# Two graph layers on one core: a new order of the loop step, with two hops directly in front of layer 1's scores, and new ends

## The chip, the cores and the metric

The kernel runs on one core of a Trainium2 chip. The time is device time of one execution in microseconds, taken as the median of several. Engines are named as the profile names them: PE (TensorE, matrix products), ACT (ScalarE), DVE (VectorE), POOL (GpSimd) and SP (SyncE, which issues the DMAs).

## What is computed

64 graphs of 128 nodes with 256 features pass through two attention layers of eight heads. In short form:

```python
# layer 0, per graph: x [128, 256], adj [128, 128]
q, k, v = x @ Wq + bq, x @ Wk + bk, x @ Wv + bv          # 8 heads of 32
p = softmax(where(adj == 0, -inf, (q @ k.T) / sqrt(32)))  # per head
x = layernorm((p @ v) @ Wo + bo + x) * gamma + beta

# layer 1
q, k, v = x @ Wq.T + bq, x @ Wk.T + bk, x @ Wv.T + bv
p = softmax(where(adj == 0, -16384, q @ k.T))             # per head
z = v
for _ in range(4):
    z = 0.9 * (p @ z) + 0.1 * v                           # a hop
x = layernorm(x + z) * gamma + beta
```

## The kernel before

The graphs go through the kernel in 32 pairs. All data is float32; a projection splits both operands into a high and a low part in a faster format and adds three of the four products, so a projection of one half is a group of six matmuls with 256 columns each. The kinds of work on PE, each a helper that records instructions, are these:

- `queries`, `keys`, `values` and `output`: projections (lines 361 and 370), two groups each for a pair and a layer. They use the whole array (the profile prints 128\*128).
- `scores(l, p)`: line 410, 16 matmuls over 32 rows of the array each (32\*128), into the four banks `psS` that both layers share.
- `turn_probs`, `turn_hop` and `turn_x1`: transposes in groups of four (lines 423, 478 and 458), on the whole array.
- `attend(p)` (layer 0's product of probabilities and values) and `hop(j, p)` (one of layer 1's four hops): line 433, 16 matmuls that write 32 columns of the array each (128\*32). The profile counts each float32 product of `scores`, `attend` and `hop` as two rows of PE.

These three forms of the array, whole, 32\*128 and 128\*32, are what the title of the change calls tile forms.

What PE leaves in a PSUM bank is taken out by ACT (`save_v`, `save_pT`, `save_oh`, `save_x1h`, `save_hop`) or by DVE (`save_q`, `save_k`, `save_ol`, `save_x1l`, `save_y`, `add_hop`, one of the hops' `save_hop`). DVE also adds the mask to the scores (`mask_scores`, four heads at a time), ACT takes the exponentials (`exp_two`, two heads at a time), DVE the reciprocals of their sums, and POOL multiplies them in (`probabilities`). The layer normalisations are on DVE, with the root on POOL (`inverse_root`).

The order is written out by hand for each engine. A software pipeline has a step `step(t)` in which PE works on pairs t-1 to t-7 at once: projections of layer 0 for one pair, its scores a step later, layer 1 for a pair two steps older, and the four hops of three more. Of the functions `begin()`, `step(t)` and `end()`, the first and the last write out what comes before and after the loop `run(step, 7, 30)`. Every engine is strictly in its own order; semaphores tie the engines together. A call `free((saved, pair))` in PE's order is a wait until the named result has been taken out of its bank, so that the next helper may write there. Each helper also waits for its own operands. The eight PSUM banks are `psS` (four) and `F[0]` to `F[3]`; which result lies in which of the four `F` is a table:

```python
ps_q = [F[0], F[3]]
ps_k = [F[2], F[1]]
ps_v = [F[0], F[2]]
...
ps_av, ps_wo, ps_x1 = F[1], F[1], F[1]
ps_h = [F[0], F[3], F[2], F[2]]
ps_u = [F[2], F[0], F[0], F[3]]
```

SP loads the first pairs and the seven weights at the start; ACT rounds a weight to its high part (`round_w`) and DVE subtracts it to the low part (`split_w`). Until the first weight has come, PE has nothing to do.

Of the kernel before, what the change touches and what calls it, by code (L numbers as in the profile page):

```python
# [79 lines left out]
def two_layers(nc, x, x_t, adj, w, rows, cols, ident_d, out):  # L80
    ctx = ExitStack()
    with ctx:
# [21 lines left out]
        NW = 7  # L104
        w_raw = [sb(f"w_raw{i}", [128, C, D]) for i in range(4, NW)]
# [13 lines left out]
        mhalf = sb("mhalf", [128, 2])  # L119

# [5 lines left out]
        def raw(i):  # L126

            if i < 4:
# [44 lines left out]
        ps_q = [F[0], F[3]]  # L173
        ps_k = [F[2], F[1]]
        ps_v = [F[0], F[2]]
        ps_T = [[[F[3], F[3]], [F[2], F[1]]],
                [[F[0], F[3]], [F[1], F[3]]]]
# [64 lines left out]
        mh_s = sem("mhalf_done")  # L242
        fold_r = sem("folds_ready")
# [20 lines left out]
        LAST_EXP = ((2, 4), (2, 4))  # L264
# [77 lines left out]
        def _(pe):  # L342
# [180 lines left out]

            def begin():
                queries(0, 1, Pair(0))
                queries(0, 0, Pair(0))
                keys(0, 0, Pair(0))
                keys(0, 1, Pair(0))
                free((q_s[0], Pair(0)))
                values(0, 1, Pair(0))  # L530
                values(0, 0, Pair(0))
                scores(0, Pair(0))
                fold_row(0, 3, ps_fold_bo)
                free((k_s[0], Pair(0)))
                keys(0, 1, Pair(1))
                free((v_s[0], Pair(0)))
                queries(0, 0, Pair(1))
                fold_row(1, 6, ps_fold)
                queries(0, 1, Pair(1))
                fold_columns()  # L540
                keys(0, 0, Pair(1))
                free((q_s[0], Pair(1)))
                values(0, 1, Pair(1))
                pe.wait_ge(fold_s, 3)
# [4 lines left out]
                turn_probs(0, 0, 0, Pair(0))  # L549
                pe.wait_ge(fold_s, 1)  # L550
                turn_probs(0, 1, 1, Pair(0))
                free((k_s[0], Pair(1)))
                turn_probs(0, 1, 0, Pair(0))
                values(0, 0, Pair(1))
                free((pT_s[0][1][1], Pair(0)))
                attend(Pair(0))
                free((pT_s[0][1][0], Pair(0)))
                keys(0, 0, Pair(2))
                free((ol_s, Pair(0)))
                output(1, Pair(0))  # L560
                output(0, Pair(0))
                free((v_s[0], Pair(1)))
                queries(0, 0, Pair(2))
                queries(0, 1, Pair(2))
                keys(0, 1, Pair(2))
                free((q_s[0], Pair(2)))
                values(0, 1, Pair(2))
                free((y_s, Pair(0)))
                turn_x1(Pair(0))
                values(0, 0, Pair(2))  # L570
                free((pT_s[0][0][0], Pair(0)))
# [4 lines left out]
                queries(1, 0, Pair(0))  # L576
                free((k_s[0], Pair(2)))
                turn_probs(0, 1, 0, Pair(1))
                free((k_s[1], Pair(0)))
                turn_probs(0, 1, 1, Pair(1))  # L580
                free((mx[0][1][1], Pair(1)))
                scores(1, Pair(0))
                free((q_s[1], Pair(0)))
                turn_probs(0, 0, 1, Pair(1))
                free((pT_s[0][1][0], Pair(1)))
                values(1, 0, Pair(0))
                free((pT_s[0][0][1], Pair(1)))
                turn_probs(0, 0, 0, Pair(1))
                values(1, 1, Pair(0))
                free((pT_s[0][1][1], Pair(1)))  # L590
                attend(Pair(1))
                free((mx[1][1][0], Pair(0)))
                scores(0, Pair(2))
                free((ol_s, Pair(1)))
                output(1, Pair(1))
                output(0, Pair(1))
                free((v_s[1], Pair(0)))
                keys(0, 1, Pair(3))
                keys(0, 0, Pair(3))
                free((v_s[0], Pair(2)))  # L600
                queries(0, 0, Pair(3))
                queries(0, 1, Pair(3))
                free((y_s, Pair(1)))
                turn_x1(Pair(1))
                free((q_s[0], Pair(3)))
                values(0, 0, Pair(3))
                free((pT_s[0][0][0], Pair(1)))
                turn_probs(0, 0, 1, Pair(2))
                free((x1l_s, Pair(1)))
                keys(1, 1, Pair(1))  # L610
                free((pT_s[0][0][1], Pair(2)))
                queries(1, 1, Pair(1))
                queries(1, 0, Pair(1))
                keys(1, 0, Pair(1))
                free((q_s[1], Pair(1)))
                turn_probs(0, 0, 0, Pair(2))
                free((mx[0][1][1], Pair(2)))
                scores(1, Pair(1))
                free((k_s[0], Pair(3)))
                turn_probs(0, 1, 0, Pair(2))  # L620
                free((k_s[1], Pair(1)))
                turn_probs(0, 1, 1, Pair(2))
                values(0, 1, Pair(3))
                free((pT_s[0][0][0], Pair(2)))
                turn_probs(1, 0, 1, Pair(0))
                free((pT_s[0][1][1], Pair(2)))
                attend(Pair(2))
                free((pT_s[0][1][0], Pair(2)))
                values(1, 1, Pair(1))
                free((mx[1][0][0], Pair(1)))  # L630
                scores(0, Pair(3))
                free((ol_s, Pair(2)))
# [4 lines left out]
                values(1, 0, Pair(1))  # L637
                free((y_s, Pair(2)))
                turn_probs(1, 1, 0, Pair(0))
                free((pT_s[1][0][1], Pair(0)))  # L640
                turn_probs(1, 1, 1, Pair(0))
                free((pT_s[1][0][0], Pair(0)))
                queries(0, 1, Pair(4))
                queries(0, 0, Pair(4))
                free((v_s[1], Pair(1)))
                keys(0, 0, Pair(4))
                keys(0, 1, Pair(4))
                free((q_s[0], Pair(4)))
                hop(0, Pair(0))
                free((pT_s[1][1][0], Pair(0)))  # L650
                turn_x1(Pair(2))
                free((hT_s[0], Pair(0)))
                values(0, 1, Pair(4))
                free((k_s[0], Pair(4)))
                turn_hop(0, Pair(0))
                free((pT_s[1][1][1], Pair(0)))
                queries(1, 1, Pair(2))
                queries(1, 0, Pair(2))
                free((x1l_s, Pair(2)))
                keys(1, 1, Pair(2))  # L660
                keys(1, 0, Pair(2))
# [3 lines left out]
                free((mx[0][1][0], Pair(3)))  # L665
                scores(1, Pair(2))
                free((pT_s[0][0][1], Pair(3)))
                turn_probs(0, 0, 0, Pair(3))
                free((k_s[1], Pair(2)))
                turn_probs(0, 1, 1, Pair(3))  # L670
                free((z_s[0], Pair(0)))
                turn_probs(0, 1, 0, Pair(3))
                free((pT_s[0][0][0], Pair(3)))
                hop(1, Pair(0))
# [1833 lines left out]
```

## Time and profile before

| | us |
|---|---|
| median of 3 runs | 775.83 (775.48 to 776.38) |
| the profiled execution | 775.56 |
| its span, first to last instruction | 773.7 |
| PE busy | 751.8 (97%) |
| ACT busy | 667.5 (86%) |
| DVE busy | 637.0 (82%) |
| POOL busy | 547.7 (71%) |
| one step of the loop, by the distance of the layer-1 scores | 22.96 |

The profile is of one execution. A row of the timeline joins instructions of one kind that follow each other; it gives the start of the first and the span until the last one's end. Matmuls are pipelined, so the start of the next row is the better measure of how long a row held PE: the difference of two starts is used in what follows. A bracket at a row's end tells how long the engine had been idle and what released it.

### The profile page before, as it was taken

What the parts mean: (1) busy time and instruction counts of PE and PEld (TensorE: products, weight loads), DVE (VectorE), ACT (ScalarE), POOL (GpSimd) and SP (SyncE); (2) the same over time, 40 slices, a digit from 0 to 9 for tenths busy, and PEclk for the clock granted to TensorE, in tenths of its full rate; (3) what the DMA queues carried; (4) which work ended last, traced back from release to release, by engine and by line L of the source; (5) the groups of instructions that cost most, each with busy time, mean ns of one, the idle gap of its engine ahead of it and who ended that gap; (6) DMA issues with size and microseconds to landing.
All of it is one profiled execution on the core that took longest, in us unless ns stands there. A gap on an engine that the chain in (4) does not pass through costs nothing.

```text
span 773.7 us, 32608 instructions
## 1 busy us (share of the span) xinstructions
PE 751.8 (97%) x11544; PEld 705.6 (91%) x11544; DVE 637.0 (82%) x3101; ACT 667.5 (86%) x2575; POOL 547.7 (71%) x418
## 2 busy tenths in 40 slices
PE   7889999999999999999999999999999999999995
PEld 6778999999999999999999999999999999998883
DVE  5778778888888888888888888888888888899787
ACT  4788999889889889889988989988988988998782
POOL 0435767666777877777777777877777786678886
PEclk9999999999999999999999999999999999999998
DMA  7101011010111101111110111110111110010012
GB/s 242 49 25 48 23 41 31 24 29 23 51 50 50 50 19 33 51 50 51 50 30 24 50 51 50 50 40 28 36 50 51 50 49 32 10 30 3 30 44 69
DMA packets 33247, 34.14 MB, mean 44 GB/s; under 512 B 2368, under 2 KB 28864, under 8 KB 33088
## 3 DMA queue, kind: packets, MB, share of 16 engines
q1 hardware_dynamic: 33088, 32.06, 13.9%
q8 instruction: 95, 1.56, 0.9%
q14 instruction: 64, 0.52, 0.2%
HBM read 23.67 MB, written 8.39 MB: 41 GB/s over the span
## 4 chain that ended last, share of the span: by engine, by line
PE 92%; issue 3%; ACT 2%; POOL 1%; DVE 1%; DMA 0%; DVEq 0%; SPq 0%; POOLq 0%; ACTq 0%
PE psF L361 23%; PE psF L433 18%; PE psF L370 17%; PE psF L423 15%; PE psS L410 9%; PE psF L478 7%; PE psF L458 2%; ACT ex L1182 1%; PE psS L493 1%; POOL pr L2249 1%; DMA pT<-in_w 0%; ACT pT L1193 0%; POOL rstd L2262 0%; PE psF L509 0%; PE psS L501 0%
## 5 line engine op out<-in xcount | busy, mean ns | idle before, releaser
L1182 ACT ACTIVATE ex<-sm,nmax 128x128 f32<-128x128 f32 x1024 | 397.8, 396 | 2.6 <-DVE nmax L1650 2.4
L2249 POOL TENSOR_TENSOR pr<-ex,rec 128x1024 f32<-128x1024 f32 x126 | 241.1, 1914 | 126.0 <-DVE rec L1659 122.5
L1650 DVE CUSTOM_DVE_ANT_0 sm<-psS,mask 128x128 f32<-128x128 f32 x1024 | 228.2, 284 | 42.2 <-PE psS L410 42.1
L1182 ACT ACTIVATION_READ_ACCUMULATOR ex<-sm,nmax 128x1 f32 x1024 | 200.3, 196 | 0.0
L1193 ACT ACTIVATE pT<-psF 128x512 f32<-128x512 f32 x256 | 139.3, 597 | 37.9 <-PE psF L423 37.6
L423 PE MATMUL psF<-ident,pr 128*128 128x128 f32 x1024 | 138.6, 276 | 1.1 <-DVE b_col L1836 0.4
L423 PEld LDWEIGHTS psF<-ident,pr 128*128 128x128 f32 x1024 | 112.5, 141 | 10.9 <-ACT pT L1193 1.3
L361 PE MATMUL psF<-xh,w_hi 128*128 128x256 f32 x512 | 111.9, 300 | 8.8 <-DVE w_lo L1589 5.5
L361 PE MATMUL psF<-xh,w_lo 128*128 128x256 f32 x512 | 103.1, 283 | 0.0
L361 PE MATMUL psF<-xl,w_hi 128*128 128x256 f32 x512 | 102.6, 282 | 0.0
L433 PE MATMUL psF<-pT,z 128*32 128x128 f32 x2976 | 98.4, 274 | 0.4 <-DVE z L1764 0.4
L361 PEld LDWEIGHTS psF<-xh,w_hi 128*128 128x128 f32 x512 | 79.0, 191 | 15.2 <-issue 13.1
L433 PEld LDWEIGHTS psF<-pT,z 128*32 128x32 f32 x2976 | 80.2, 110 | 5.7 <-issue 1.8
L1650 DVE DVE_READ_ACCUMULATOR2_ANT nmax<- 128x1 f32 x1024 | 84.9, 83 | 0.0
L361 PEld LDWEIGHTS psF<-xh,w_lo 128*128 128x128 f32 x512 | 79.5, 191 | 0.0
L361 PEld LDWEIGHTS psF<-xl,w_hi 128*128 128x128 f32 x512 | 79.3, 190 | 0.0
L2270 POOL TENSOR_TENSOR xb<-x_in,bo_row 128x512 f32<-128x512 f32 x32 | 41.7, 1302 | 47.6 <-DVE y L1689 47.6
L410 PE MATMUL psS<-kT,qT 32*128 32x128 f32 x2048 | 75.1, 283 | 0.1
L478 PE MATMUL psF<-ident,hT 128*128 128x128 f32 x496 | 73.5, 273 | 1.0 <-ACT hT L1216 0.9
L410 PEld LDWEIGHTS psS<-kT,qT 32*128 32x128 f32 x2048 | 63.0, 186 | 10.8 <-issue 6.4
L2262 POOL TENSOR_TENSOR rstd<-ve,mhalf 128x2 f32<-128x2 f32 x63 | 47.0, 746 | 36.0 <-DVE ve L1721 35.4
L478 PEld LDWEIGHTS psF<-ident,hT 128*128 128x128 f32 x496 | 57.0, 140 | 2.2 <-ACT hT L1216 1.5
(94 smaller groups left out, 1440.5 us busy)
## 6 DMA issues: line engine op xcount, KB each, us to landing
xt_in<-in_x_t SPq DMA_DIRECT2D x32, 256.0 KB, 3.3
x_in<-in_x SPq DMA_DIRECT2D x32, 256.0 KB, 3.0
out<-o_t SPq DMA_DIRECT2D x30, 256.0 KB, 2.2
adj_in<-in_adj SPq DMA_DIRECT2D x32, 128.0 KB, 2.3
pT<-in_w SPq DMA_DIRECT2D x4, 256.0 KB, 3.9
row<-in_rows SPq DMA_DIRECT2D x1, 768.0 KB, 7.5
w_raw<-in_w SPq DMA_DIRECT2D x3, 256.0 KB, 7.7
out<-o_t SPq DMA_DIRECT2D x4, 128.0 KB, 1.8
```

Source lines behind the costliest of these rows:

```text
L361: last = nc.tensor.matmul(dst[:, c * T:(c + 1) * T], w_p[e][:, i, kc, c * 128:(c + 1) * 128], x_p[a][:, kc, :], start=(n == 0 and kc == 0) ...
L370: last = nc.tensor.matmul(dst[:, b * D:(b + 1) * D], x_p[a](kc), w_p[e][:, i, kc, :], start=(n == 0 and kc == 0), stop=(n == 2 and kc == C ...
L410: last = nc.tensor.matmul(psS[:, o:o + N], qT[l][r, c, b * N:(b + 1) * N], kT[l][r, c, b * N:(b + 1) * N], start=True, stop=True)
L423: last = nc.tensor.transpose(ps_T[l][b][c][:, g * N:(g + 1) * N], pr[l][:, b, G * c + g, :], ident[:, :])
L433: last = nc.tensor.matmul(dst[32 * g:32 * g + 32, o:o + N], src[:, b, h * HD:(h + 1) * HD], p_T[:, b, h, :], start=True, stop=True)
L478: last = nc.tensor.transpose(ps_u[j][:, o:o + 128], hT[p.parity][:, b * C + c, :], ident[:, :])
L1182: e = nc.scalar.activation(ex[l][:, b, h, :], sm[l][:, b, h, :], ACT.Exp, scale=-1.0, bias=nmax[l][:, b, h:h + 1], accum_out=tot[l][:, b, ...
L1193: nc.scalar.activation(pT[l][p.parity][:, b, G * c:G * c + G, :], ps_T[l][b][c][:, :].rearrange("p (g n) -> p g n", g=G), ACT.Copy).then_i ...
L1650: last = nc.vector.tensor_tensor_reduce(sm[l][:, b, h, :], psS[:, o:o + N], mask[p.parity][:, b, :], -1.0, BIG, ALU.add, ALU.min, nmax[l][ ...
L2249: nc.gpsimd.tensor_tensor(pr[l][:, b, :, :], ex[l][:, b, :, :], rec[l][:, b, :].unsqueeze(2).broadcast_to([128, H, N]), ALU.mult).then_inc ...
L2262: nc.gpsimd.tensor_tensor(rstd[l][:, :], ve[l][:, :], mhalf[:, :], ALU.pow).then_inc(rstd_s[l].sem, 1)
L2270: nc.gpsimd.tensor_tensor(xb[:, :, :], x_in[p.parity][:, :, :], both(bo_row[:, :, :]), ALU.add).then_inc(xb_s.sem, 1)
```

## The change

The step of every engine's order is written anew, and so are the orders before and after the loop. What is computed, and by which engine, is unchanged but for five additional products of a tile of zeros.

- In PE's step the hops 0 and 2 move from a place ahead of layer 1's projections to a place between these projections and the layer-1 scores. Behind the layer-0 scores now stand the output projections, where transposes stood. The step's form of the array then changes six times instead of seven. In the whole program it changes 218 times instead of 245.
- Hop 0 of a pair stands one step later against the pair's probabilities, and the banks `F` are dealt anew.
- ACT, DVE and POOL have new orders in the step. The loop runs from 9 to 30 instead of 7 to 30, with two more steps written out in `begin()`.
- DVE's first instruction sets a tile `zeros` to zero, and PE multiplies it with itself five times (`keep_warm(WARM)`) ahead of its first projection. The result goes to a bank that is overwritten later.
- In `begin()` the first pair's scores stand directly behind its keys, and its values come behind them.
- `LAST_EXP`, which tells after how many exponentials the last pair's halves can be divided, follows the new order of the last pair.

The core of the diff, PE's step as it reads now, with the lines that go away cut to those around the moved hops:

```diff
-        ps_q = [F[0], F[3]]
-        ps_k = [F[2], F[1]]
+        ps_q = [F[3], F[3]]
+        ps_k = [F[0], F[2]]
         ps_v = [F[0], F[2]]
...
-        ps_av, ps_wo, ps_x1 = F[1], F[1], F[1]
-        ps_h = [F[0], F[3], F[2], F[2]]
-        ps_u = [F[2], F[0], F[0], F[3]]
+        ps_av, ps_wo, ps_x1 = F[1], F[3], F[2]
+        ps_h = [F[2], F[2], F[0], F[3]]
+        ps_u = [F[2], F[3], F[3], F[1]]
...
+            def keep_warm(times):
+
+                for _ in range(times):
+                    nc.tensor.matmul(ps_fold[:, :256], zeros[:, :128], zeros[:, :256], start=True, stop=True)
+
+            pe.wait_ge(zeros_s, 1)
+            keep_warm(WARM)
...
             def step(t):
-                free((z_s[2], t - 7))
-                values(0, 0, t - 2)
-                free((mx[0][1][0], t - 3))
-                scores(1, t - 4)
...
-                hop(0, t - 5)
-                free((k_s[0], t - 1))
-                hop(2, t - 6)
-                free((z_s[3], t - 7))
-                queries(1, 0, t - 3)
-                queries(1, 1, t - 3)
...
+                keys(1, 1, t - 4)
+                free((z_s[1], t - 7))
+                queries(1, 0, t - 4)
+                queries(1, 1, t - 4)
+                free((k_s[1], t - 4))
+                hop(0, t - 6)
+                free((k_s[0], t - 2))
+                hop(2, t - 7)
+                free((mx[0][1][1], t - 3))
+                scores(1, t - 4)
+                free((hT_s[0], t - 6))
+                turn_hop(0, t - 6)
...
+                free((z_s[0], t - 6))
+                turn_probs(0, 1, 1, t - 3)
+                free((pT_s[0][0][0], t - 3))
+                turn_probs(0, 1, 0, t - 3)
+                values(0, 1, t - 2)
+                free((pT_s[0][0][1], t - 3))
+                turn_hop(2, t - 7)
+                free((pT_s[0][1][0], t - 3))
+                attend(t - 3)
+                free((pT_s[0][1][1], t - 3))
+                hop(1, t - 6)
+                free((z_s[2], t - 7))
+                hop(3, t - 7)
+                free((mx[1][0][0], t - 4))
+                scores(0, t - 2)
+                free((hT_s[3], t - 7))
+                output(0, t - 3)
+                output(1, t - 3)
...
+                turn_x1(t - 3)
...
+                free((x1l_s, t - 3))
+                keys(1, 0, t - 3)
```

The three places of the order that follow are shown as the instructions stand in a row. A row is line, operation, what it writes and reads, the shape and how many in a row; `psF` is one of the banks F, `pr` the probabilities, `pT` their transposes, `xh` and `xl` the halves of the input, `hT` a hop's result. PE in the loop before, from the end of the layer-0 values to the layer-0 scores:

```order
L370 MATMUL psF<-w_hi,xh 128x256 x2
L370 MATMUL psF<-w_lo,xh 128x256 x2
L370 MATMUL psF<-w_hi,xl 128x256 x2
L410 MATMUL psS<-kT,qT 128x128 x16
L423 MATMUL psF<-ident,pr 128x128 x12
L370 MATMUL psF<-w_hi,xh 128x256 x2
L370 MATMUL psF<-w_lo,xh 128x256 x2
L370 MATMUL psF<-w_hi,xl 128x256 x2
L433 MATMUL psF<-pT_1,z 32x128 x16
L433 MATMUL psF<-pT,v 32x128 x16
L433 MATMUL psF<-pT_0,z 32x128 x16
L410 MATMUL psS<-kT,qT 128x128 x16
```

PE in the loop now, from the last layer-1 projection to the first layer-0 values:

```order
L364 MATMUL psF<-xh,w_hi 128x256 x2
L364 MATMUL psF<-xh,w_lo 128x256 x2
L364 MATMUL psF<-xl,w_hi 128x256 x2
L436 MATMUL psF<-pT_0,v 32x128 x16
L436 MATMUL psF<-pT_1,z 32x128 x16
L413 MATMUL psS<-kT,qT 128x128 x16
L481 MATMUL psF<-ident,hT 128x128 x4
L426 MATMUL psF<-ident,pr 128x128 x8
L373 MATMUL psF<-w_hi,xh 128x256 x2
```

The layer-1 scores stood between a projection and transposes; two hops now stand between the projection and them.

ACT in the loop before, from the evictions of the layer-0 transposes on (`ex,tot` are exponentials, `oh` is attend's result, `v` the values):

```order
L1193 ACTIVATE pT<-psF 128x512 x3
L1182 ACTIVATE ex,tot<-sm,nmax 128x128 x2
L1172 ACTIVATE xh<-xt_in 128x512
L1216 ACTIVATE hT<-psF 128x512
L1201 ACTIVATE oh<-psF 128x512
L1165 ACTIVATE v<-psF 128x512
L1216 ACTIVATE hT<-psF 128x512
L1182 ACTIVATE ex,tot<-sm,nmax 128x128 x8
```

The same stretch now:

```order
L1326 ACTIVATE pT<-psF 128x512 x4
L1305 ACTIVATE xh<-xt_in 128x512
L1315 ACTIVATE ex,tot<-sm,nmax 128x128 x2
L1334 ACTIVATE oh<-psF 128x512
L1315 ACTIVATE ex,tot<-sm,nmax 128x128 x2
L1349 ACTIVATE hT<-psF 128x512 x2
L1298 ACTIVATE v<-psF 128x512
L1315 ACTIVATE ex,tot<-sm,nmax 128x128 x8
```

All four evictions now stand together, and pairs of exponentials stand on both sides of `oh`; both hops' evictions come behind it.

PE at the start before, from the last keys of pair 0 to the layer-0 scores and on:

```order
L361 MATMUL psF<-xl,w_hi 128x256 x2
L370 MATMUL psF<-w_hi,xh 128x256 x2
L370 MATMUL psF<-w_lo,xh 128x256 x2
L370 MATMUL psF<-w_hi,xl 128x256 x2
L370 MATMUL psF<-w_hi,xh 128x256 x2
L370 MATMUL psF<-w_lo,xh 128x256 x2
L370 MATMUL psF<-w_hi,xl 128x256 x2
L410 MATMUL psS<-kT,qT 128x128 x16
L509 MATMUL psF<-pT_1,spread_col 128x256 x2
```

The same place now:

```order
L364 MATMUL psF<-xl,w_hi 128x256 x2
L413 MATMUL psS<-kT,qT 128x128 x16
L512 MATMUL psF<-pT_1,spread_col 128x256 x2
L373 MATMUL psF<-w_hi,xh 128x256 x2
L373 MATMUL psF<-w_lo,xh 128x256 x2
L373 MATMUL psF<-w_hi,xl 128x256 x2
```

The two groups of values moved from ahead of the scores to behind the first of the small products that fold biases into the weights.

## Rows read from the trace of the kernel before

**Rows 1.** The page, busy time of each engine and its share of the span.

```profile
PE 751.8 (97%) x11544; PEld 705.6 (91%) x11544; DVE 637.0 (82%) x3101; ACT 667.5 (86%) x2575; POOL 547.7 (71%) x418
```

**Rows 2.** Busy time by window: stretch, its length, PE, PEld, DVE, ACT, POOL, clock.

```profile
400.06:423.02 22.96, 22.96 (x361) 21.89 (x360) 19.23 (x97) 20.56 (x81) 17.25 (x14) 1.00 0.16 43
```

**Rows 3.** Timeline of PE in that step: start us, span us, instruction, count.

```profile
399.74 0.39 PE L370 MATMUL psF<-w_hi,xl 128*128 128x256 f32 x2
400.06 1.17 PE L410 MATMUL psS<-kT,qT 32*128 32x128 f32 x32
401.17 1.53 PE L423 MATMUL psF<-ident,pr 128*128 128x128 f32 x12
402.45 0.48 PE L370 MATMUL psF<-w_hi,xh 128*128 128x256 f32 x2
...
404.23 1.06 PE L433 MATMUL psF<-pT,v 128*32 128x128 f32 x32
405.11 1.06 PE L433 MATMUL psF<-pT,z 128*32 128x128 f32 x32
406.09 1.17 PE L410 MATMUL psS<-kT,qT 32*128 32x128 f32 x32
...
412.38 1.48 PE L423 MATMUL psF<-ident,pr 128*128 128x128 f32 x12
413.61 0.49 PE L361 MATMUL psF<-xh,w_hi 128*128 128x256 f32 x2
...
416.99 1.06 PE L433 MATMUL psF<-pT,z 128*32 128x128 f32 x32
417.97 0.50 PE L361 MATMUL psF<-xh,w_hi 128*128 128x256 f32 x2
418.31 0.40 PE L361 MATMUL psF<-xh,w_lo 128*128 128x256 f32 x2
418.55 0.40 PE L361 MATMUL psF<-xl,w_hi 128*128 128x256 f32 x2
```

**Rows 4.** Timeline of PE ahead of the loop, scores with a projection behind.

```profile
65.09 1.17 PE L410 MATMUL psS<-kT,qT 32*128 32x128 f32 x32
66.19 0.50 PE L370 MATMUL psF<-w_hi,oh 128*128 128x256 f32 x2
66.53 0.40 PE L370 MATMUL psF<-w_lo,oh 128*128 128x256 f32 x2
```

**Rows 5.** The page's groups: count, busy us, mean ns of one, idle before.

```profile
L1182 ACT ACTIVATE ex<-sm,nmax 128x128 f32<-128x128 f32 x1024 | 397.8, 396 | 2.6 <-DVE nmax L1650 2.4
L2249 POOL TENSOR_TENSOR pr<-ex,rec 128x1024 f32<-128x1024 f32 x126 | 241.1, 1914 | 126.0 <-DVE rec L1659 122.5
L1650 DVE CUSTOM_DVE_ANT_0 sm<-psS,mask 128x128 f32<-128x128 f32 x1024 | 228.2, 284 | 42.2 <-PE psS L410 42.1
L1193 ACT ACTIVATE pT<-psF 128x512 f32<-128x512 f32 x256 | 139.3, 597 | 37.9 <-PE psF L423 37.6
```

**Rows 6.** Timeline of ACT in that step, the eviction behind attend.

```profile
405.36 0.60 ACT L1201 ACTIVATE oh<-psF 128x512 fp32r<-128x512 f32 x1 [0.16 <-PE psF L433]
```

**Rows 7.** Timeline of the front, PE and the third weight's split on DVE.

```profile
6.51 0.63 PE L361 MATMUL psF<-xl,w_hi 128*128 128x256 f32 x2
6.94 0.63 PE L361 MATMUL psF<-xh,w_hi 128*128 128x256 f32 x2
7.96 0.69 DVE L1589 TENSOR_TENSOR w_lo<-pT,w_hi 128x512 fp32r<-128x512 f32 x1 [1.31 <-ACT w_hi L1150]
12.06 1.17 PE L410 MATMUL psS<-kT,qT 32*128 32x128 f32 x32
50.28 0.50 PE L361 MATMUL psF<-xh,w_hi 128*128 128x256 f32 x2 [1.55 <-ACT v L1165]
59.89 1.17 PE L410 MATMUL psS<-kT,qT 32*128 32x128 f32 x32
```

**Rows 8.** Timeline of PE at the end, the last scores.

```profile
739.96 1.17 PE L410 MATMUL psS<-kT,qT 32*128 32x128 f32 x32
```

More of the change, by code:

```diff
@@ L616, in begin @@
-                turn_probs(0, 0, 0, Pair(2))
-                free((mx[0][1][1], Pair(2)))
+                free((pT_s[0][0][1], Pair(1)))
+                output(0, Pair(1))
+                output(1, Pair(1))
+                values(1, 1, Pair(0))
+                free((y_s, Pair(1)))
+                queries(0, 0, Pair(3))
+                free((v_s[0], Pair(2)))
+                keys(0, 1, Pair(3))
+                queries(0, 1, Pair(3))
+                free((v_s[1], Pair(0)))
+                turn_x1(Pair(1))
@@ L647, in begin @@
-                keys(0, 1, Pair(4))
-                free((q_s[0], Pair(4)))
[L649 to L656, printed above, removed]
+                turn_probs(1, 1, 0, Pair(0))
+                free((pT_s[0][1][1], Pair(2)))
+                values(1, 0, Pair(1))
@@ new lines, in begin @@
+                turn_probs(0, 1, 1, Pair(3))
+                free((pT_s[0][0][0], Pair(3)))
+                turn_probs(0, 1, 0, Pair(3))
+                values(0, 0, Pair(4))
+                free((pT_s[0][1][0], Pair(3)))
+                attend(Pair(3))
+                free((pT_s[0][1][1], Pair(3)))
+                hop(1, Pair(0))
+                free((mx[1][1][0], Pair(2)))
+                scores(0, Pair(4))
+                free((pT_s[0][0][1], Pair(3)))
+                output(0, Pair(3))
@@ new lines, in begin @@
+                free((z_s[2], Pair(0)))
+                hop(3, Pair(0))
+                free((mx[1][1][0], Pair(3)))
+                scores(0, Pair(5))
+                free((hT_s[3], Pair(0)))
+                output(0, Pair(4))
+                output(1, Pair(4))
+                free((hT_s[1], Pair(1)))
+                values(1, 0, Pair(3))
+                free((ol_s, Pair(4)))
+                turn_probs(1, 0, 1, Pair(2))
+                free((v_s[0], Pair(5)))
+                turn_probs(1, 1, 0, Pair(2))
@@ new lines, in begin @@
+                keys(0, 0, Pair(6))
+                keys(0, 1, Pair(6))
+                free((pT_s[1][0][0], Pair(2)))
+                turn_hop(3, Pair(0))
+                free((x1l_s, Pair(4)))
+                keys(1, 0, Pair(4))
+                keys(1, 1, Pair(4))
+                free((z_s[1], Pair(1)))
+                queries(1, 0, Pair(4))
+                queries(1, 1, Pair(4))
+                free((k_s[1], Pair(4)))
+                hop(0, Pair(2))
+                free((k_s[0], Pair(6)))
@@ new lines, in begin @@
+                scores(0, Pair(6))
+                free((hT_s[3], Pair(1)))
+                output(0, Pair(5))
+                output(1, Pair(5))
+                free((hT_s[1], Pair(2)))
+                values(1, 0, Pair(4))
+                free((ol_s, Pair(5)))
+                turn_probs(1, 0, 1, Pair(3))
+                free((v_s[0], Pair(6)))
+                turn_probs(1, 1, 0, Pair(3))
+                free((y_s, Pair(5)))
+                queries(0, 0, Pair(7))
+                queries(0, 1, Pair(7))
@@ L830, in end @@
+                keys(1, 1, Pair(27))
+                keys(1, 0, Pair(27))
+                free((z_s[1], Pair(24)))
+                queries(1, 1, Pair(27))
+                queries(1, 0, Pair(27))
+                free((k_s[1], Pair(27)))
                 hop(0, Pair(25))
@@ new lines, in end @@
+                hop(3, Pair(27))
+                free((pT_s[0][1][0], Pair(31)))
+                attend(Pair(31))
+                free((pT_s[0][1][1], Pair(31)))
+                hop(1, Pair(28))
+                free((hT_s[2], Pair(27)))
+                turn_probs(1, 1, 0, Pair(29))
+                free((hT_s[3], Pair(27)))
+                output(0, Pair(31))
+                output(1, Pair(31))
+                free((hT_s[1], Pair(28)))
+                values(1, 1, Pair(30))
+                free((ol_s, Pair(31)))
@@ L1579, in _ @@
             begin()
-            run(step, 7, 30)
+            run(step, 9, 30)
             end()
@@ L2475, in _ @@
             begin()
-            run(step, 7, 30)
+            run(step, 9, 30)
             end()
```

2076 lines of the change are left out of this document (1135 added, 941 removed).

## The prediction

> **What bounds the kernel now.** I read the busy shares first, then the stretch of one loop step, then TensorE (PE) row by row. PE has the largest share [rows 1]. In one loop step, 400.06 to 423.02 us, it is busy for the whole 22.96 us, at a granted clock of 1.00; ACT, the next, is busy for 20.56 us of them [rows 2]. No PE instruction between 103 and 630 us has an idle time beside it. So each step lasts as long as PE's stream, and a step shortens only if that stream does. Layer-1 scores mark the steps; 24 of them follow at this distance.
>
> So the question is what the stream is made of. Its rows show a plain pitch and surcharges where the kind of work changes. A projection pair starts 0.24 us after the last (418.31 to 418.55 in [rows 3]); a hop of 32 rows takes 0.88 us before another hop (404.23 to 405.11); scores take 1.11 us (400.06 to 401.17). The surcharges:
> - projection to scores: 399.74 to 400.06 is 0.32, so 0.08 over the pitch;
> - scores to transposes: twelve take 1.28 us behind scores (401.17 to 402.45) and 1.23 behind a projection (412.38 to 413.61), so 0.05 to 0.06;
> - hop to scores: 405.11 to 406.09 is 0.98, so 0.10;
> - hop to projection: the hop takes 0.98 (416.99 to 417.97) and the first pair 0.34 (417.97 to 418.31), so 0.10 + 0.10 = 0.21 with the third digit of the averages;
> - scores to projection is not in the loop of before. It stands at 65.09: the scores take 1.10 us to 66.19 and the next pair 0.34 to 66.53 [rows 4], so 0.10.
>
> **The step, part by part.** What is computed in a step stays: 14 projection groups, 2 scores, 5 hop products, 13 transpose groups. By the order of the instructions the step loses one projection-to-scores change (0.083), one scores-to-transposes (0.057) and its only hop-to-projection (0.208), together 0.348. It gains one hop-to-scores (0.104) and one scores-to-projection (0.10). Entries from transposes into projections stay five, into hops one, and transposes behind transposes (0.08 each) seven. Net -0.144 us, a step of 22.82; over 24 steps **-3.4 us**. The bounds of the one price that comes from a single place, scores to projection, are 0.06 (as to transposes) and 0.21 (as the dearest change), hence -4.4 to -0.8; I take 0.10, since [rows 4] show just this pair of kinds.
>
> The Trainium skill ("TensorEngine Tiling (Array Packing)", Tiling Modes) says that a change of the tiling mode, though not of the tile within it, drains TensorE. By that rule alone one change of seven goes, at the mean price of the seven (0.82 / 7 = 0.117), and the step term would be -2.8. The rows contradict an equal price: they run from 0.06 to 0.21.
>
> The other engines must follow a PE that no longer pauses anywhere. I laid the step out with PE dense and everyone else in the new order, an exponential instruction pair 0.77 us apart, evictions 0.50 (the spans in [rows 5] overlap by 0.1), 0.25 us from a hop's end to its eviction (404.23 and 0.88, then 405.36) [rows 6]. The tight places, in us from the start of the PE step:
> - Layer-1 keys end at 0.71, DVE saves them by 1.6, needed at 2.23; queries 2.23, saved 3.1, needed by the scores at 4.11.
> - Hop 0 ends 3.12, its DVE eviction 4.4, needed at 5.22; its transpose ends 5.71 and the add, now between two maskings, ends 6.9, needed at 7.29.
> - The last layer-0 transposes end 8.08; four evictions in a row on ACT end about 9.0, and attend wants them at 9.40.
> - Hop 3 ends 12.17; ACT gets to it at 12.4 and ends at 13.0; the output projection, which takes the same bank, wants it at 13.28.
> - The layer-0 normalisation ends 19.4 behind POOL's root, its transpose is at 19.81; the low half of x1 is ready 21.7 and used at 22.02.
> Every wait closes, with 0.1 to 0.7 us to spare once 0.1 to 0.25 us for the signal is taken off. ACT needs 20.4 us of 22.82, DVE 19.3, POOL 17.2. So I cost the new waits at nothing. What covers them is the distance on PE; if it is gone, each 0.1 us costs 2.4 us of the run. SP's order of loads and stores is the same, and its stores wait for an output that POOL now finishes earlier.
>
> **The front.** Before, PE's first pairs are 0.43 us apart (6.51 to 6.94 [rows 7]), against 0.24 later: 256 columns at 1.2 and at 2.4 GHz. Eleven such rows cost 2.2 us. Up to the second pair's layer-1 scores PE further loses some 10 us in waits, the longest 1.55 us for ACT's copy of the layer-1 values (50.28). Five products of a zero tile now run from about 1 us, when nothing else is there. Bounds of the warm-up: 0 (the clock still low at 5.5 us) and -2.2. But behind it stands DVE, which splits the third weight at 7.96 and only then saves q and k: the first scores come at 10.9 instead of 12.06.
> From there I followed the new order with the durations of [rows 5] (POOL's product 1.9 us, four masked heads 0.85 us). Pair 0's attend comes at 24.8, though pair 1's layer-0 scores are now ahead of it and 1.8 us later than before; pair 0's layer-1 scores come at 39.0. Pair 1's come at 56.2 instead of 59.89 [rows 7]: the copy of the layer-1 values is no longer asked for straight behind the outputs but three projections later. PE has 0.7 us less work ahead of that point, so the front's own gain is 3.0 us. Ends: -5 (half of the waits gone) and +1 (the late scores of pair 1 set the pace). I take **-3.0**.
>
> **The tail.** Before, the last scores start at 739.96 [rows 8] and the span ends at 773.7, 33.7 us, with 22.3 us of PE work by the prices above. The new order has 24.3 us behind its last scores and as much less ahead of them; the surcharges outside the 24 steps shrink by 0.6 us. The 33.7 us are a chain of exponentials, four hops and the statistics, with room for 2 us. **-0.6**, ends -2.6 and +2.5 (that work on the chain, and a half).
>
> Sum against the profiled run: 775.56 - 3.4 - 3.0 - 0.6 = 768.6 us. It lies 0.3 below the median of the runs, 775.83, so **769.0**.
>
> **Rivals.**
> 1. The thin waits fail a little: attend or the output projection waits 0.1 us in each step. For it: both have the least to spare, and a signal from ACT to PE can take 0.25. Against it: ACT is idle several times shortly ahead. 24 x 0.1 = 2.4: 771.4.
> 2. The front gains nothing: pair 1's scores, 1.8 us late, set the pace, or the clock stays low. 775.8 - 3.4 - 0.6 + 0 to 1: 771.8 to 772.8.
> 3. The changes of form are not cheaper: a hop in front of scores costs, with other banks and weights, what its two old neighbours did, and the scores' exit 0.21. Then the step stays at 22.9: 772 to 775.5.
> 4. **Slower.** ACT's eviction of hop 3 comes one exponential pair late (0.77 us). It has 0.3 us on PE, so the output projection, and with it the save of y, the normalisation and the next layer-1 keys, stands 0.5 us in every step. For it: ACT has 2.4 us to spare in a step, in pieces of 0.1 to 0.8, and the scores' masking waits right behind. Against it: in the new order only one such pair stands between the evictions of attend and of the hops. 24 x 0.5 - 7 = +5: 781. It decides from 0.29 us a step.
>
> **How the numbers follow.** Chances: the forecast 0.60, rival 1 0.14, rival 2 0.10, rival 3 0.06, rival 4 0.10. A measurement of this kernel can tell about 0.2%, 1.6 us, from no change: 774.3 and 777.4 are the bounds. The forecast and rivals 1 and 2 lie below but for a small part, rival 3 half: faster 0.83, same 0.07, slower 0.10. The range: the forecast's step and front with their ends give 764.5 to 773; rivals 1 and 2 lie inside, most of rival 3 up to 775 is taken in, rival 4 and the lowest corner are left out: 765 to 775.
>
> **What would show it.** A loop step of 22.80 to 22.84 us by the distance of the layer-1 scores, PE busy all through it. Scores followed by a projection: 1.10 and 0.34. Projection pairs 0.24 apart by 6 us. Pair 1's layer-1 scores near 56 us, and 33 to 35 us from the last scores to the end. I am wrong if PE shows idle time in the loop, ahead of attend or of the output projection above all; if the step is 22.9 or more; or if pair 1's layer-1 scores come after 59 us.

## The result, and the profile after

The changed kernel takes 772.67 us (median of five runs, 772.15 to 773.18) against 775.83 for the kernel before: a ratio of 0.9957, with a 95% interval of 0.9946 to 0.9968. It is faster by 3.2 us. The forecast was 6.8 us; the time lies inside the range, but more than half of the forecast gain did not come.

The page's busy line, answering [rows 1], and the window over one loop step, answering [rows 2], first:

```profile
PE 753.6 (98%) x11554; PEld 711.4 (92%) x11554; DVE 639.3 (83%) x3102; ACT 675.4 (88%) x2575; POOL 543.7 (70%) x418
```

```profile
374.43:397.28 22.85, 22.85 (x364) 21.91 (x361) 19.29 (x97) 20.91 (x81) 17.13 (x14) 1.00 0.16 43
```

PE is again busy for the whole step, at a granted clock of 1.00, and the undisturbed step is 22.85 us long (22.853 on the average) instead of 22.96. The surcharges are where the prediction put them; the timeline of PE answers [rows 3] and [rows 4] (start us, span us, instruction, count):

```profile
396.29 1.06 PE L436 MATMUL psF<-pT,z 128*32 128x128 f32 x32
397.28 1.17 PE L413 MATMUL psS<-kT,qT 32*128 32x128 f32 x32
398.38 0.66 PE L481 MATMUL psF<-ident,hT 128*128 128x128 f32 x4
...
405.34 1.17 PE L413 MATMUL psS<-kT,qT 32*128 32x128 f32 x32
406.44 0.50 PE L373 MATMUL psF<-w_hi,oh 128*128 128x256 f32 x2
406.78 0.40 PE L373 MATMUL psF<-w_lo,oh 128*128 128x256 f32 x2
```

The hop ahead of scores takes 0.99 (0.98 in [rows 3]). Scores followed by a projection take 1.10, and the first pair behind them 0.34, as in [rows 4].

The run falls into three stretches, with pair 3's layer-1 scores and those 24 steps later as marks (spans of the profiled executions, 773.7 and 771.3 us). "Held" is a_hold, an experiment below.

| stretch | before | after | change | forecast | held |
|---|---|---|---|---|---|
| start to pair 3's layer-1 scores | 101.58 | 100.17 | -1.41 | -5.6 | 98.09 |
| 24 loop steps | 551.07 | 549.23 | -1.84 | -3.4 | 548.74 |
| from there to the end | 121.05 | 121.90 | +0.85 | +2.0 | 121.97 |

The prediction gives its terms for step, front and tail; their division over these stretches is made here. The forecast of the first stretch is the -3.0 of the front and 2.6 us of PE's work, by the prices of the prediction, that the new order does behind the loop instead of ahead of it; that of the last is what remains of -7.0. So the loop gave about half of what was forecast and the front next to nothing: with 2.6 us less work ahead of its mark it is only 1.41 us earlier. Pair 1's layer-1 scores stand at 59.90, where they were at 59.89 [rows 7], and not at 56.2. PE's idle brackets up to there, without the first one, add up to 5.9 us before and 6.0 after: none of the waiting went away.

Where the front lost its time is seen in PE's timeline from the first scores on:

```profile
9.14 0.39 PE L364 MATMUL psF<-xl,w_hi 128*128 128x256 f32 x2
10.92 1.17 PE L413 MATMUL psS<-kT,qT 32*128 32x128 f32 x32 [1.38 <-DVE kT L1836]
...
14.18 0.40 PE L373 MATMUL psF<-w_hi,xl 128*128 128x256 f32 x2
15.48 1.10 PE L512 MATMUL psF<-w_raw,spread_col 128*128 128x256 f32 x4 [0.90 <-DMA w_raw<-in_w]
16.42 2.35 PE L523 MATMUL psF<-col,w_raw 128*128 128x1 f32 x16
18.63 0.77 PE L364 MATMUL psF<-xh,w_hi 128*128 128x256 f32 x2
19.20 0.63 PE L364 MATMUL psF<-xh,w_lo 128*128 128x256 f32 x2
...
24.61 1.60 PE L426 MATMUL psF<-ident,pr 128*128 128x128 f32 x12
26.14 1.17 PE L413 MATMUL psS<-kT,qT 32*128 32x128 f32 x32
```

The first scores come at 10.92, as forecast, behind a wait of 1.38 us for DVE's save of the keys. Then PE waits 0.90 us for the sixth weight's load, and from 18.63 on the projection pairs are 0.43 us apart again, the spacing of 1.2 GHz, up to 24.3. The windows say the same (0.50 from 22 to 24 too, 0.90 behind it); the last columns are the granted clock, the DMA share and GB/s:

```profile
14.00:16.00 2.00, 1.10 (x8) 0.87 (x8) 2.00 (x21) 2.00 (x10) 0.00 (x0) 1.00 0.86 289
16.00:18.00 2.00, 2.00 (x17) 1.95 (x15) 1.33 (x6) 2.00 (x11) 0.73 (x1) 0.90 0.10 29
18.00:20.00 2.00, 2.00 (x10) 2.00 (x11) 1.16 (x2) 2.00 (x12) 2.00 (x2) 0.50 0.33 125
20.00:22.00 2.00, 2.00 (x12) 2.00 (x11) 0.83 (x3) 2.00 (x7) 1.53 (x2) 0.50 0.18 23
```

In the kernel before the same view shows 1.00 in every one of these windows. A clock at half speed for some six microseconds of dense work is about three lost; the second pair's layer-0 scores come at 26.14, where the walk through the new order had them at 23.6 (1.8 us later than the 21.84 of before).

### The profile page after: what moved, and what is told of

It is laid out like the page before. It is cut to its first block, busy times and chain, and to the rows that moved or that the text cites. A ratio compares the mean times of both kernels' runs of the same rounds, so it can differ in the third digit from the quotient of the medians.

```text
span 771.3 us, 32629 instructions
## 1 busy us (share of the span) xinstructions
PE 753.6 (98%) x11554; PEld 711.4 (92%) x11554; DVE 639.3 (83%) x3102; ACT 675.4 (88%) x2575; POOL 543.7 (70%) x418
## 4 chain that ended last, share of the span: by engine, by line
PE 92%; DVE 2%; ACT 2%; issue 1%; DMA 1%; SPq 1%; POOL 0%; POOLq 0%; DVEq 0%; ACTq 0%
PE psF L364 23%; PE psF L436 18%; PE psF L373 17%; PE psF L426 14%; PE psS L413 9%; PE psF L481 7%; PE psF L461 2%; ACT ex L1315 1%; DMA w_raw<-in_w 1%; SPq L304 0%; PE psF L523 0%; DVE sm L1847 0%; ACT pT L1326 0%; DVE o_t L1930 0%; DVE bst L1898 0%
## 5 line engine op out<-in xcount | busy, mean ns | idle before, releaser
L2517 POOL TENSOR_TENSOR pr<-ex,rec 128x1024 f32<-128x1024 f32 x126 | 238.0, 1899 | 124.4 <-DVE rec L1856 121.9
L1315 ACT ACTIVATION_READ_ACCUMULATOR ex<-sm,nmax 128x1 f32 x1024 | 194.4, 190 | 0.0
L426 PE MATMUL psF<-ident,pr 128*128 128x128 f32 x1024 | 135.8, 274 | 0.6 <-ACT pT L1326 0.3
L426 PEld LDWEIGHTS psF<-ident,pr 128*128 128x128 f32 x1024 | 115.4, 141 | 3.2 <-issue 1.3
L436 PE MATMUL psF<-pT,z 128*32 128x128 f32 x2976 | 93.5, 273 | 0.0
L436 PEld LDWEIGHTS psF<-pT,z 128*32 128x32 f32 x2976 | 81.9, 110 | 1.7 <-issue 1.2
L481 PE MATMUL psF<-ident,hT 128*128 128x128 f32 x496 | 76.1, 276 | 0.2 <-ACT hT L1349 0.2
L2579 POOL TENSOR_TENSOR o_t<-o_t,row 128x512 f32<-128x512 f32 x30 | 38.7, 1289 | 47.5 <-DVE o_t L1930 47.5
L2530 POOL TENSOR_TENSOR rstd<-ve,mhalf 128x2 f32<-128x2 f32 x63 | 44.2, 702 | 26.0 <-DVE ve L1918 23.0
```

The lines of the kernel that those rows point to most:

```text
L426: last = nc.tensor.transpose(ps_T[l][b][c][:, g * N:(g + 1) * N], pr[l][:, b, G * c + g, :], ident[:, :])
L436: last = nc.tensor.matmul(dst[32 * g:32 * g + 32, o:o + N], src[:, b, h * HD:(h + 1) * HD], p_T[:, b, h, :], start=True, stop=True)
L481: last = nc.tensor.transpose(ps_u[j][:, o:o + 128], hT[p.parity][:, b * C + c, :], ident[:, :])
L1315: e = nc.scalar.activation(ex[l][:, b, h, :], sm[l][:, b, h, :], ACT.Exp, scale=-1.0, bias=nmax[l][:, b, h:h + 1], accum_out=tot[l][:, b, ...
L2517: nc.gpsimd.tensor_tensor(pr[l][:, b, :, :], ex[l][:, b, :, :], rec[l][:, b, :].unsqueeze(2).broadcast_to([128, H, N]), ALU.mult).then_inc ...
L2530: nc.gpsimd.tensor_tensor(rstd[l][:, :], ve[l][:, :], mhalf[:, :], ALU.pow).then_inc(rstd_s[l].sem, 1)
```

## Experiments

Two theories of the front stood against each other. CLOCK: the fall of the granted clock at 18 us ate the gain. CHAIN: the saves on DVE and ACT behind pair 1's late scores pace the front, and the clock only stretches a PE that would wait anyway.

**Filling PE's waits.**

```
@@ a_hold: begin() on PE
                 keys(0, 0, Pair(0))
+                keep_warm(3, ps_fold_bo)
                 scores(0, Pair(0))
...
                 free((q_s[0], Pair(0)))
+                keep_warm(2)
                 fold_row(1, 6, ps_fold)
```

> The changed kernel with five more products of the zero tile, in the two places of the front in which PE stood idle: three ahead of pair 0's layer-0 scores (PE waited 1.38 us there, to 10.92) and two ahead of the fold of the sixth weight (0.90 us, to 15.48). Nothing else is changed. Theory CLOCK (the front's gain was lost because TensorE's granted clock fell to 0.50 from 18 to 24 us): the projection pairs behind the fold are 0.24 us apart instead of 0.43, pair 1's layer-0 scores come at 23.5 to 24 instead of 26.14, pair 1's layer-1 scores at 57 to 58 instead of 59.90, and the run takes 770 to 771 us. Theory CHAIN (the saves on DVE and ACT behind pair 1's late scores pace the front whatever the clock): the clock stays up, pair 1's layer-1 scores still come at 59.5 to 60, and the run takes 772.5 us. The loop step stays at 22.855 us by both.

Measured: 770.96 us (770.62 to 771.73), ratio 0.9941, interval 0.9925 to 0.9958. PE's timeline and windows over the same stretch:

```profile
10.65 1.17 PE L413 MATMUL psS<-kT,qT 32*128 32x128 f32 x32
...
14.14 1.03 PE L530 MATMUL psF<-zeros 128*128 128x256 f32 x4
15.41 1.10 PE L512 MATMUL psF<-w_raw,spread_col 128*128 128x256 f32 x4 [0.24 <-DMA w_raw<-in_w]
16.35 1.84 PE L523 MATMUL psF<-col,w_raw 128*128 128x1 f32 x16
18.05 0.48 PE L364 MATMUL psF<-xh,w_hi 128*128 128x256 f32 x2
18.38 0.40 PE L364 MATMUL psF<-xh,w_lo 128*128 128x256 f32 x2
...
23.98 1.17 PE L413 MATMUL psS<-kT,qT 32*128 32x128 f32 x32
```

```profile
18.00:20.00 2.00, 1.97 (x17) 1.80 (x17) 0.91 (x2) 2.00 (x11) 2.00 (x2) 1.00 0.29 114
20.00:22.00 2.00, 1.88 (x16) 1.66 (x14) 0.89 (x3) 2.00 (x7) 1.82 (x2) 1.00 0.30 79
```

The clock stays at 1.00, pairs are 0.24 apart, and pair 1's layer-0 scores come at 23.98. Its layer-1 scores come at 57.85, 2.05 earlier. CLOCK is right as far as it goes. But 57.85 is not 56.2: part of the gain is still missing.

**The products at the start alone.** a_nowarm sets their number from 5 to 0 in the changed kernel; b_warm puts them into the kernel before.

> The changed kernel without the five products of the zero tile at the start. Theory CLOCK: the first projection pairs are 0.43 us apart again up to some 9.5 us, the first scores come at 11.5 to 12 instead of 10.92; if it is the waits at 9 to 15 us that let the clock fall, it falls here as well and the run takes 773 us; if the fall needs the early rise, it does not come, and the run is faster than 772.7. Theory CHAIN: only the first scores move, pair 1's layer-1 scores come within 0.5 us of 59.9, and the run is 772.5 to 773.5 us.

> The kernel before with the five products of the zero tile at the start and nothing else. Its loop is the old one, so its steps should be 22.96 us and a pair of projections 0.236 us apart as in the first trace of before; if the pair is 0.237 here, that number changes from one execution to the next and is no part of the change. First pairs 0.24 us apart by 7 us. Theory CLOCK: the old order holds PE busy from 12 to 20 us, so the clock does not fall, but the first scores still wait for the third weight's split and come at 11 to 11.5 instead of 12.06; the run takes 774.8 to 775.8 us.

Measured: a_nowarm 772.05 us (771.9 to 772.53), 0.9953, interval 0.9938 to 0.9968, so no slower than with them. Its first scores come at 11.41; the clock falls in its trace too, but later and for less long (0.50 from 20 to 22 us, 0.70 in the two behind). b_warm 775.31 beside 775.65, ratio 0.9992, interval 0.9982 to 1.0001: the same, although its first scores come at 11.29 instead of 12.06. Of these 0.77 us 0.40 are left at pair 3's layer-1 scores (101.18 instead of 101.58); most of the rest goes into longer waits behind them. b_warm's loop step is 22.96 us and its pairs are 0.236 apart, as in the first trace of before.

**Which wait.** Each of the two fillings alone.

> Of the two fillings of the run before (a_hold), only the first: three products of the zero tile ahead of pair 0's layer-0 scores, none ahead of the fold of the sixth weight. If the clock fell because of the wait for the keys (1.38 us, to 10.92), it holds here and the run takes 771 us, pair 1's layer-0 scores at 24. If it fell because of the wait for the sixth weight (0.90 us, to 15.48) and the one-column products behind it, it falls here too: pair 1's layer-0 scores at 25.8 to 26, 772.5 us. If both are needed, something between, the fall later or shorter.

> Only the second filling: two products of the zero tile ahead of the fold of the sixth weight, none ahead of the scores. The mirror of the run above: 771 us if the wait for the sixth weight let the clock fall, 772.5 us if it was the wait for the keys.

Measured: a_gap1 771.28 us in ten runs, 770.4 to 771.9, at mean granted clocks of 0.994 to 0.997 and in no clear groups. a_gap2 772.2 us in ten runs, and they fall into two groups: three at a clock of 0.997 to 0.998 take 770.4 to 770.9, the seven at 0.995 to 0.996 take 771.4 to 772.8. In both traces the clock held (pair 1's layer-0 scores at 24.04 and 24.08), so the difference is in the executions that were not traced. By the times the wait for the keys is the more important one. In how many executions the clock fell in the front can't be read off the mean alone: every trace also ends with 2.6 to 5.8 us at 0.50, and before, whose clock does not fall in between, has a mean of 0.996.

**The changed kernel again, a cold start, and one projection moved.** a_cold is a_hold with no products at the start. a_fill is a_hold with

```
@@ a_fill: begin() on PE
+                free((pT_s[0][1][1], Pair(1)))
+                values(1, 0, Pair(0))
                 free((pT_s[0][1][0], Pair(1)))
                 attend(Pair(1))
-                free((pT_s[0][1][1], Pair(1)))
-                values(1, 0, Pair(0))
```

> The changed kernel once more, unchanged, beside the two below on one chip. Theory CLOCK: its granted clock falls in the front in nearly every execution, so its times lie 1.5 to 2 us above those of a_hold (770.96), at 772.5 to 773, and the mean granted clock of its runs stays at 0.993 to 0.995 where that of a_hold is 0.996 to 0.997.

> a_hold without the five products at the very start: nothing of the zero tile ahead of the first queries, three products ahead of pair 0's layer-0 scores, two ahead of the fold of the sixth weight. Theory CLOCK: the first pairs are 0.43 us apart again, so the first scores come 0.5 to 0.8 us later than in a_hold (10.65), but the clock, once up, is held: pair 1's layer-0 scores at 24.3 to 24.8 and 771.3 to 771.8 us. If the products at the start are what keeps the clock up, it falls here and the run takes 772.5 us or more.

> a_hold with one projection moved: the layer-1 values of pair 0's first batch run ahead of pair 1's attend, where PE waits 0.94 us for the last copy of the transposed probabilities, and no longer behind it. With the clock held, S(1, pair 1) comes at 57.85 us in a_hold, 1.65 later than the 56.2 of the prediction. Theory WAITS ON PE (that remainder is time in which PE could have worked): the layer-0 scores of pair 2 and all behind come 0.7 us earlier, pair 1's layer-1 scores at 57.1 to 57.2, 770.3 us. Theory CHAIN (the remainder is the chain attend, eviction, low half, output, save, statistics, root, normalisation, transpose, split, in which PE's own part is small): the output projection still waits for the low half, pair 1's layer-1 scores come within 0.25 us of 57.85, 770.9 us.

Measured: a_again 772.32 us, 0.9954, interval 0.9940 to 0.9967. Its six runs are two groups: 770.5, 771.1 and 771.5 at clocks of 0.997 to 0.998, and 773.2, 773.4 and 774.2 at 0.992 to 0.994. The expectation that it falls nearly always was wrong. The executions of the lower clock are some 2.5 us longer (773.6 against 771.0 on the average) in one and the same kernel on one chip; only the first, of 773.2, was traced, and the clock falls in it from 17.5 to 24.3 us. The faster group is as fast as a_hold. a_cold takes 772.45 us, and its clock is down between 19 and 23 us: the second branch of its expectation, but for 0.05 us in the time. But the trace of a_fill, which has the products at the start and both fillings, shows such a fall as well, from 19.2 to 22.6 us, although up to there its PE order is that of a_hold, where the clock held. So the fillings do not hold the clock in every execution, and that the products at the start help them is not shown: 0.6 of the 1.3 us between a_cold and a_fill is there already at the first scores (11.55 and 10.94).

a_fill takes 771.17 us, 0.9935, interval 0.9922 to 0.9948. Because of the fall its stretch is compared from pair 1's layer-0 scores to its layer-1 scores: 24.95 to 58.44 is 33.49 us, against 33.87 in a_hold. Of the 0.7 us that PE won, 0.4 remain, and its waits say why:

```profile
43.23 0.50 PE L373 MATMUL psF<-w_hi,xh 128*128 128x256 f32 x2 [0.25 <-ACT pT L1328]
...
45.54 1.17 PE L413 MATMUL psS<-kT,qT 32*128 32x128 f32 x32 [0.31 <-DVE nmax L1849]
...
52.31 0.66 PE L461 MATMUL psF<-ident,xn 128*128 128x128 f32 x4 [0.71 <-ACT v L1300]
...
54.47 0.47 PE L364 MATMUL psF<-xh,w_hi 128*128 128x256 f32 x2 [0.79 <-DVE xl L1879]
```

The 0.7 and the 0.8 us behind the output projection stay whole. Neither theory's number was met (0.7 or under 0.25); it lies nearer to CHAIN. The chain itself is seen in a_hold, DVE's timeline from the save of y to the low half of pair 1's x1:

```profile
47.90 0.69 DVE L1888 TENSOR_TENSOR y<-psF,xb 128x512 f32<-128x512 f32 x1
48.62 0.75 DVE L1900 BATCH_NORM_STATS2 bst<-y 128x6 f32<-128x256 f32 x2
49.41 0.25 DVE L1913 BATCH_NORM_AGGREGATE mv<-bst 128x2 f32<-128x6 f32 x2
49.69 0.17 DVE L1920 TENSOR_SCALAR ve<-mv 128x2 f32<-128x2 f32 x1
...
50.69 0.73 DVE L1932 TENSOR_SCALAR xn<-y,mv,rstd 128x256 f32<-128x256 f32 x2
...
53.05 0.69 DVE L1879 TENSOR_TENSOR xl<-psF,xh 128x512 fp32r<-128x512 f32 x1 [0.68 <-ACT xh L1343]
```

PE's transposes of its result, and the keys behind them:

```profile
51.73 0.66 PE L461 MATMUL psF<-ident,xn 128*128 128x128 f32 x4 [0.69 <-ACT v L1300]
...
53.89 0.47 PE L364 MATMUL psF<-xh,w_hi 128*128 128x256 f32 x2 [0.79 <-DVE xl L1879]
```

The root on POOL:

```profile
49.94 0.70 POOL L2532 TENSOR_TENSOR rstd<-ve,mhalf 128x2 f32<-128x2 f32 x1 [9.51 <-DVE ve L1920]
```

Six microseconds from 47.90 to 53.89, when PE takes up the keys again, with small gaps: the longest is before PE's transposes, which start 0.3 us behind the normalisation (51.42), when ACT's copy of the values has come. The distance from pair 1's layer-0 to its layer-1 scores is 33.76 us in after, 33.87 in a_hold, 33.79 in a_nowarm, 33.88 in a_gap2. The prediction's walk had 56.2 - 23.6 = 32.6.

**The price of the seventh change.** Here the question is the loop: 0.108 us a step where 0.144 was forecast. In each of the 21 steps that the loop runs (not 24, as the expectations have it) one more product of projection form (128x128 against 256 columns, into the score bank ahead of the scores), once between two projections and once between hop 2 and the scores:

```
@@ a_one_in: step(t) on PE
                 queries(1, 0, t - 4)
+                free((mx[0][1][1], t - 3))
+                dummy()
                 queries(1, 1, t - 4)
@@ a_one_out: step(t) on PE
                 free((mx[0][1][1], t - 3))
+                dummy()
                 scores(1, t - 4)
```

> The changed kernel with one more product in each of the 24 loop steps (the first 128x128 of the first weight against 256 columns of it, into the score bank ahead of the scores, which write over it), put between the two layer-1 query projections, that is between like and like. It is half a projection pair: the step grows by 0.118 to 0.12 us, from 22.855 to 22.975, the run by 2.8 us, if nothing else is late. It is the reference for the run with the same product elsewhere.

> The same product in each step, but between hop 2 and layer 1's scores, so that hops are again followed by a projection and that by scores: the seventh change of form is back. Theory PRICES (the surcharges of the prediction are right, and what the step lacks of the forecast gain, 0.037 us, lies elsewhere): hop to projection 0.104 + 0.104, projection to scores 0.083, less hop to scores 0.104, so the step is 0.187 longer than in the run with the product between like and like: 23.16, and the run 4.5 us longer. Theory EQUAL (every change costs the mean of the seven, 0.117): 23.09 and 2.8 us. Theory FREE (a change costs next to nothing, and the step gained by something else): the two runs within 1 us of one another.

Measured: the undisturbed step is 22.973 us in a_one_in and 23.167 in a_one_out, 0.194 apart; medians 774.73 and 779.99. PE's timeline of both, a_one_in first:

```profile
397.04 0.40 PE L364 MATMUL psF<-xl,w_hi 128*128 128x256 f32 x2
397.27 0.28 PE L841 MATMUL psS<-w_hi 128*128 128x256 f32 x1
397.39 0.40 PE L364 MATMUL psF<-xh,w_hi 128*128 128x256 f32 x2
```

```profile
403.13 1.06 PE L436 MATMUL psF<-pT,z 128*32 128x128 f32 x32
404.12 0.38 PE L841 MATMUL psS<-w_hi 128*128 128x256 f32 x1
404.43 1.17 PE L413 MATMUL psS<-kT,qT 32*128 32x128 f32 x32
```

The same product is worth 0.12 between like and like, and 0.31 between a hop and scores. PRICES had 0.187, EQUAL 0.117: together, the surcharges read from the rows hold to 0.007 us. (21 such differences are 4.1 of the 5.3 us between the medians; in the traces the stalls told of below take 0.9 us more in a_one_out.) The rule of the Trainium skill that the prediction weighed ("TensorEngine Tiling (Array Packing)", Tiling Modes: a change of mode drains TensorE) gives no price; at one price for all changes the difference would have been 0.117, and the measurement decides against that.

## Why the prediction was half right

**What bounds the kernel** was right: PE is busy all through the step before and after, ACT at 20.91 of 22.85 us and DVE at 19.29 do not set it, and no wait of rival 1 or rival 4 appeared in the regular step. There the output projection follows 1.10 us behind the scores' start, without a wait for hop 3's bank.

**The step**, forecast -0.144 and measured -0.108 (2.59 us over the 24 steps, of which 0.75 went into stalls, told below), was right in its mechanism and mis-sized by 0.036 us, 0.9 us in the run. The surcharges are not the cause, as a_one_out shows for the dearest of them. Over twenty steps of a_gap1, which has no stall, the transposes gave 0.058 a step against before (forecast 0.057), hops and scores nothing (nothing); it is the projections that gave 0.049 instead of 0.087. A plain pair from 140 to 620 us, with projections on both sides, takes 0.2363 us on the average in the two traces with the old loop and 0.2373 to 0.2375 in the eight with the new one that hold no further product in the loop; there are 42 pairs in a step. Nearly all of it is in the pairs of line 361 (364 in the new kernel), 0.2357 and 0.2372 to 0.2375, where those of line 370 (373) stay within 0.0003. From place to place in a step a plain pair takes 0.232 to 0.244, alike in every step of a trace. Why the new places are dearer is open; no experiment separated it. (24 times 0.144 is 3.46, which the prediction gives as 3.4.)

**Stalls** of 0.15 to 0.5 us that no step of the prediction had: in some steps PE's rows, nearly always the layer-0 scores, take longer without a wait that the timeline names. Two rows of PE's timeline in such a step of after:

```profile
428.19 1.46 PE L413 MATMUL psS<-kT,qT 32*128 32x128 f32 x32
429.58 0.51 PE L373 MATMUL psF<-w_hi,oh 128*128 128x256 f32 x2
```

1.39 instead of 1.10 (405.34 to 406.44, above). After has two, 0.75 us together; a_again two, a_hold, a_nowarm and a_fill one each, a_gap1, a_gap2 and a_cold none; with the further product in the loop they are longer, two of 0.6 and 0.8 us in a_one_in and four of together 2.3 us in a_one_out, of which the longest, 1.2 us, is in rows of a hop. The two traces with the old loop have none. They sit at different steps. In each stalled step SP's issue of the load of x_t, about a microsecond ahead, takes 0.5 to 1.4 us where it mostly takes 0.34. But issues as long stand in steps without a stall too, and in the traces with the old loop, so this does not show the cause, and nothing was tried.

**The front** is the step that failed: "I take -3.0", with "half of the waits gone" as its far end. PE's waits ahead of pair 1's layer-1 scores, 5.9 us by the idle brackets and not "some 10", only moved: 1.38 and 0.90 us new at the start, 0.94, 0.69 and 0.80 from 44 us on in place of 1.14 and 1.55. In place of the -3.0 stands +1.2 (the mark 1.41 earlier, with 2.6 us less work ahead of it), a miss of 4.2 us in two halves:
- 2.1 us, the granted clock, as the traces of after and a_hold differ by it at the mark. The prediction followed the order from 10.9 us on with durations of the full clock, and asked only whether the clock would be up by 5.5 us, not whether it would stay. It is rival 2 that came, at its 771.8 to 772.8 us, with 0.10 of the chances, and by a mechanism beside the one it names: the clock did not stay low, it rose early and fell again. That the total lies in rival 2's interval is partly luck: the loop gave 1.6 us less than rival 2 has it, the last stretch 1.15 more. What should have been seen is that the new order makes PE wait where the old one had it dense: 1.38 us for the keys, since the pairs ahead of them are done faster, and 0.90 us for the sixth weight, which the fold now wants earlier. The first follows from [rows 7]: pairs at 0.24 instead of 0.43 us end before DVE, busy with the third weight's split and the save of q, gets to k.
- 2.1 us, the walk. With the clock held, the same mark comes 3.49 us earlier instead of 5.6. Attend of pair 0 came at 25.15 (forecast 24.8), pair 0's layer-1 scores at 39.91 (39.0), pair 1's at 57.85 (56.2). The chain of small instructions on DVE, POOL and ACT between output and the next keys takes 6.0 us, and PE, with its other work done, waits 0.69 and 0.79 us in it. a_fill shows that moving one projection recovers only 0.4 of it; other orders were not tried.

**The warm-up**'s bounds of 0 and -2.2 us hold; the value is at the upper end, nothing, with the waits behind it left open.

**The tail**: from the last scores, at 736.86, to the end are 34.5 us (33 to 35 forecast). The last stretch was forecast 2.0 longer and is 0.85 longer; PE's idle brackets in it shrink from 3.1 to 2.1 us, so the 1.15 us gained there seem to be more of PE's moved work lying beside the chain than the prediction dared to take.

Together: 4.2 lost in the front, 0.9 in the projections' pitch, 0.75 in stalls, 1.15 won at the end. That takes 4.6 to 4.7 us off the 7.0 forecast; the span is 2.4 us shorter. With the five further products (a_hold, a_fill) the kernel takes 771.0 to 771.2 us by its medians.

The range of 765 to 775 holds the result, but its working does not come out: from 769.0 the ends given for step and front lead to 766.0 and 775.6, not to 764.5 and 773.

## What to carry to other kernels

A shorter stream on the bounding engine is worth about what the rows of that stream say, here three quarters of it, and one extra instruction put in two places of a loop checks the surcharges to some nanoseconds. Ahead of the loop no engine bounds: there an earlier start is kept only if each instruction behind it is ready earlier too, and otherwise turns into waits. On TensorE such waits can cost twice, once as idle time and once more as a lower clock for the dense work behind them; so look for PE's waits in the new order, and try products of zeros in them where nothing else is at hand. Here they made the lower clock rarer, by the times of the runs, but did not rule it out.

## What the hardware showed

- The clock fell to 0.50 (1.2 GHz) at about 18 us though PE's longest single wait since its start was 1.38 us: it had been busy 1.10 us of the two from 14 to 16, then came sixteen one-column products (2.21 us). In before the same one-column products stand among dense projections, and the clock stays at 1.00.
- Whether and when it falls differs between executions of the same order: in the traces at 17.6 us in after and 17.5 in a_again, at 19.2 in a_fill and not at all in a_hold, whose PE order is the same as a_fill's up to there. By the mean granted clocks, three of six runs of a_again (0.992 to 0.994 against 0.997 to 0.998) and perhaps seven of ten of a_gap2 (0.995 to 0.996 against 0.997 to 0.998) have a fall, and 2.6 and 1.6 us go with it on the average.
- The windows of after from 2 to 6 us show a granted clock of 1.00 while its zero products and first pairs run at half the later rate (0.43 us between pairs up to 7.2 us). Up to the first change that is recorded, the spacing of the rows is the better witness.
